# Two SyncE changes around the modulated stage: the rows of steps 61 and 62 copied from GpSimd's queue, and eight loads issued in turn with the stores

## The chip, the cores and the metric

The kernel runs on one core of one Trainium2 chip. A core has five engines that work side by side, each through its own list of instructions in order, and that wait for one another by semaphores: TensorE (PE, matmuls into PSUM; its weight loads are shown as PEld), VectorE (DVE), ScalarE (ACT), GpSimd (POOL) and SyncE (SP, which here only issues DMAs). SP, ACT and POOL can all issue DMAs, each through its own queue; the DMAs are carried out by 16 DMA engines that the queues share. The metric is device time in microseconds: 706.84 us, the median of 3 runs (706.7 to 707.31).

## The reference, cut to what matters

The input `x` has shape (128, 64, 256): a batch of B = 128, T = 64 steps and D = 256 features; `cond_1024` is (128, 256). Four residual layers follow one another, each with `cond` as its starting state:

```python
x = x + L0(x, cond)   # h = tanh(h @ Wh + x_t @ Wx + b), 64 steps
x = x + L1(x, cond)   # w = scale * weight * y, rows of w normalised;
                      # E = x.reshape(b, in_f, img_size)   (no transpose!)
                      # out = einsum('boi,bil->bol', w, E).reshape(b, img_size, out_f)
x = x + L2(x, cond)   # gated unit, 64 steps:
                      #   z = sigmoid([x_t, h] @ Wz + bz); r = sigmoid([x_t, h] @ Wr + br)
                      #   c = tanh([x_t, r * h] @ Wh + bh); h = (1 - z) * h + z * c
                      #   every 4th step the next state is tanh(h @ Wp + bp)
x = x + L3(x, cond)   # fused gates, 64 steps:
                      #   hidden, output = split(sigmoid([x_t, h] @ w_W + w_b))
                      #   mem = x_t @ wx_W + wx_b + hidden * (h @ wh_W + wh_b)
                      #   h = output * h + (1 - output) * tanh(mem)
```

In L1 the reshape lays the 64 x 256 values of one batch element out in another shape: the value of step t and feature 64q + l becomes row 4t + q, column l of E (256 rows, 64 columns). So one step of `x` becomes four rows of E, and E is complete only when the last step of L0 is there.

## The kernel before

**Stages.** The profile shows three. Until about 121 us L0's recurrence runs, one step each 1.8 us. From there to about 167 us the modulated layer L1 runs on TensorE. From 167 us to the end L2 and L3 run as one loop over t, L3 one step behind L2.

**L0.** TensorE adds each step's input part two steps ahead and then the part of the state; ACT takes the tanh (`hT`), and DVE adds it to the input, `X[:, t] += hT`, and counts `x1_ready` up by one (line 675). `X` stays in SBUF with features on the partitions.

**How E comes about.** E needs another layout: row 4t + q on a partition, all (l, b) along it. Groups of 4 steps are stored to the DRAM buffer `x1_rows` and loaded from it again, row by row, by SP's queue, two groups by ACT's. Only the last group (steps 60 to 63) has no time for a group's round trip:

- steps 60 and 61: SP stores each alone (`store_x1(.., 1, last_stored[j])`), and ACT loads it back (`load_e_step`, line 281), four rows of 32 KB.
- steps 62 and 63: copied within SBUF, without DRAM. `copy_rows` (line 268) waits for `x1_ready` and issues two DMAs, each from 64 partitions of X into one row of E (32 KB). SP copies both halves of step 62 and the first of step 63 (six DMAs), ACT the second half of step 63 (two).

All of these count up the semaphore `e_second`, which must reach `E_SECOND` before the second half of E is read.

**The modulated stage.** There are 32 pieces `i` of E: i = 0 to 15 are the first 128 rows (k = 0), i = 16 to 31 the last 128 rows (k = 1), 512 columns each. Each piece goes through a pipeline: DVE multiplies it by y into one of four `product` buffers (line 637, `modulate(i)`), ACT rounds that to half precision (`ey_high`, line 456), and POOL subtracts to get the low part (line 393). `modulate(i)` waits until POOL has done piece i - 4, since the product buffer is its own then; `modulate(16)` also waits for `e_second`. ACT's and POOL's lists hold pieces 0 to 12 between the last steps of L0, which is where POOL has idle time.

TensorE makes 32 output tiles (half m of the output features, column block g) from these: for each k two matmuls with the high part (`high(n, k)`) and one with the low part (`low(n, k)`). Of seven tiles (`AHEAD`) the k = 0 part is done before the last half of E is there. 20 matmuls on `ones` (40 records in the trace) stand as filler ahead of the last of these, in a fixed count. Then comes an order written out by hand: high(0), high(1), high(3), low(0), high(5), low(1), tile 2, ... for k = 1. Tile 2 needs the bank that tile 0 leaves, so it waits for `mod_ready` >= 1.

DVE multiplies each finished tile by the gain into one of four buffers `mod` (line 687, `evacuate(n)`) and SP stores it to the DRAM buffer `l1_rows` (`store_mod(n)`, line 323). `evacuate(n)` waits for the store of tile n - 4. Tile 20 completes the first half of the output rows (`HALF_DONE` = 21). Then SP waits for its stores and issues the loads of the first eight steps of L1's result (`load_l1`, line 330, 128 KB each), and after them the stores of tiles 21 to 31. TensorE starts the last stage after tile 29 and asks for `mod_ready` >= 28.

The last stage is one long loop in which TensorE has 144 matmuls of 128 columns in most steps, and some more where a state is propagated.

Of the kernel before, what the change touches and what calls it, by code (L numbers as in the profile page):

```python
# [14 lines left out]
KC = D // P  # L15
# [11 lines left out]
SLOTS = 8  # L27
MODS = 4
W_HIGH_AT = 24
E_FIRST = 32 * 4 + 16 * 4  # L30
E_SECOND = 32 * 4 + 16 * 3 + 16 * 2 + 16 * 8
SCALAR_LOADS = {58: 13, 61: 14}
TILES = [(0, 0), (0, 1)]
for _n in range(2, 7):
# [2 lines left out]
HALF_DONE = TILES.index((0, NG - 1)) + 1  # L37
# [12 lines left out]
def build_kernel(nc, a, out):  # L50
# [6 lines left out]
    with ctx:  # L57
# [3 lines left out]
        def sem(name):  # L61
            return ctx.enter_context(nc.semaphore(name))

        X = sb("X", [P, T, KC, B])
# [87 lines left out]
        last_stored = [sem(f"last_stored{i}") for i in range(2)]  # L152
        e_first = sem("e_first")
        e_second = sem("e_second")
        xmax_ready = sem("xmax_ready")
        squares_ready = sem("squares_ready")
        norm_sum = sem("norm_sum")
# [108 lines left out]
        def e_step_at(j):  # L266
            return 32 + 16 * j + 3

        def copy_rows(queue, j, c):
            t = T - GROUP + j  # L270
            queue.wait_ge(x1_ready, t + 1)
            for h in range(2):
                at = e_step_at(j) + 4 * (2 * c + h)
                queue.dma_start(E[at:at + 1, 1, :].rearrange("p (l b) -> p l b", b=B),  # L274
                                X[64 * h:64 * h + 64, t, c, :]).then_inc(e_second, 16)

        def load_e_step(queue, j):
            t = T - GROUP + j
            at = e_step_at(j)
            queue.wait_ge(last_stored[j], 16)  # L280
            queue.dma_start(E[at:at + 13:4, 1, :], x1_rows[4 * t:4 * t + 4, :]).then_inc(e_second, 16)
# [7 lines left out]
        @block.sync  # L289
        def _(sp):  # L290
            for i, (first, end) in enumerate(X_CHUNKS):
                if i == 1:
                    sp.dma_start(small[:, :], a["small"]).then_inc(small_loaded, 16)
                if i == 5:
                    half = Z0 + 6
                    sp.dma_start(W[:, 0:half * CW], a["w"][:, 0:half * CW]).then_inc(w_loaded[0], 16)
                    sp.dma_start(W[:, half * CW:], a["w"][:, half * CW:]).then_inc(w_loaded[1], 16)
                sp.dma_start(X[:, first:end, :, :], a["x"][:, first:end, :, :]).then_inc(x_loaded[i], 16)  # L298

            x1_t = x1_rows.rearrange("(n h) (l b) -> (h l) n b", h=2, b=B)  # L300

            def store_x1(first, count, done):
                sp.wait_ge(x1_ready, first + count)
                sp.dma_start(x1_t[:, KC * first:KC * (first + count), :],
                             X[:, first:first + count, :, :].rearrange("p t c b -> p (t c) b")).then_inc(done, 16)

            last = T // GROUP - 1
            for g in range(last):
                store_x1(GROUP * g, GROUP, x1_stored[g % 4])
                if 1 <= g <= 13:  # L310
                    if g == 9:
                        sp.wait_ge(w_lo_ready, CHUNKS)
                    load_e(sp, g - 1)
            for j in range(2):
                store_x1(GROUP * last + j, 1, last_stored[j])
            copy_rows(sp, 2, 0)
            copy_rows(sp, 2, 1)
            copy_rows(sp, 3, 0)

            def store_mod(n):  # L320
                m, g = TILES[n]
                sp.wait_ge(mod_ready, n + 1)
                sp.dma_start(l1_rows[m * P:(m + 1) * P, g * 512:(g + 1) * 512],
                             mod[:, n % MODS, :, :]).then_inc(mod_stored[n % MODS], 16)

            def load_l1(t):
                rows = l1_rows[4 * t:4 * t + 4, :].rearrange("(c h) (l b) -> (h l) c b", c=KC, b=B)
                if t >= SLOTS:
                    sp.wait_ge(x2_ready, t - SLOTS + 1)
                sp.dma_start(L1T[:, t % SLOTS, :].rearrange("p (c b) -> p c b", b=B), rows  # L330
                             ).then_inc(l1_loaded[t % SLOTS], 16)

            def wait_rows(count):
                for i in range(MODS):
                    sp.wait_ge(mod_stored[i], 16 * ((count - i + MODS - 1) // MODS))

            for n in range(HALF_DONE):
                store_mod(n)
            wait_rows(HALF_DONE)
            for t in range(SLOTS):  # L340
                load_l1(t)
            for n in range(HALF_DONE, 2 * NG):
                store_mod(n)

            def store_out(first, end):
                sp.wait_ge(x4_ready, end)
                sp.dma_start(out[:, first:end, :, :], X[:, first:end, :, :]).then_inc(stored, 16)

            for t in range(T):
                if t + SLOTS == T // 2:  # L350
                    wait_rows(2 * NG)
                if t + SLOTS < T:
                    load_l1(t + SLOTS)
                if t % GROUP == GROUP - 1 and t >= 2 * GROUP - 1:
                    store_out(t - 2 * GROUP + 1, t - GROUP + 1)
            for t in range(T - GROUP, T - 1):
                store_out(t, t + 1)
            sp.wait_ge(last_ready, 1)
            sp.dma_start(out[:, T - 1, :, :], X[:, T - 1, :, :]).then_inc(stored, 16)
            sp.wait_ge(stored, 16 * (T // GROUP - 1 + GROUP))  # L360

        @block.gpsimd
        def _(pool):
# [7 lines left out]
            for nth in range(REFINEMENTS):  # L371
                if nth:
# [16 lines left out]
            pool.partition_all_reduce(peak_all[:, XP:], peak[:, XP:], P, bass.bass_isa.ReduceOp.max  # L389
                                      ).then_inc(x_peak_shared, 1)  # L390
            for i in range(2 * NG):
                pool.wait_ge(ey_hi_ready, i + 1)
                pool.tensor_tensor(ey_part(i, 1), product[:, i % RINGS, :], ey_part(i, 0), ALU.subtract
                                   ).then_inc(ey_lo_ready, 1)
# [44 lines left out]
        def _(act):  # L439
# [33 lines left out]
                if t in EY_HI_AT:  # L473
                    ey_high(EY_HI_AT.index(t))
            load_e_step(act, 0)
            copy_rows(act, 3, 1)
            load_e_step(act, 1)

            def gate(dst, bank, func, column, b, ready):
                for f in range(KC):  # L480
# [8 lines left out]
            def scale_input(g):  # L489
                if g < T // GROUP - 1:  # L490
                    act.wait_ge(x1_stored[g % 4], 16 * (g // 4 + 1))
                else:
                    for stored_step in last_stored:
                        act.wait_ge(stored_step, 16)
                    act.wait_ge(e_second, E_SECOND)
                x = X[:, GROUP * g:GROUP * (g + 1), :, :].rearrange("p t c b -> p (t c b)")
                nc.scalar.activation(x, x, ACT.Copy, scale=scale[:, SA:SA + 1]).then_inc(x_scaled, 1)

# [37 lines left out]
        def _(dve):  # L536
# [91 lines left out]
            def modulate(i):  # L628
# [3 lines left out]
                    dve.wait_ge(e_first, E_FIRST)  # L632
                if i == NG:
                    dve.wait_ge(e_second, E_SECOND)
                if i >= RINGS:
                    dve.wait_ge(ey_lo_ready, i - RINGS + 1)
                nc.vector.tensor_tensor(product[:, i % RINGS, :].rearrange("p (l b) -> p l b", b=B),  # L637
# [91 lines left out]
            for t in range(T + 2):  # L729
                s, u = t - 1, t - 2  # L730
                h = state_into(t)
# [313 lines left out]
```

## Time and profile before

| | |
|---|---|
| median of 3 runs | 706.84 us (706.7 to 707.31) |
| the profiled execution: its own time | 706.5 us |
| span of its trace | 704.5 us |
| PE busy | 694.0 us, 99% of the span |
| DVE / ACT / POOL busy | 72% / 63% / 57% of the span |
| chain that ended last | 96% PE, 2% DMA, 1% SP's queue |

Times in the trace are microseconds from the start of the span; 2.0 us of the execution lie around the span. "Busy" counts an engine's own work. A queue's row (SPq, ACTq) shows how long a DMA's issue kept the queue, not how long its transfer took. The chain of waits is followed back from the last instruction: at each step to what released it. Where it runs over PE alone, PE had work without a break. TensorE's granted clock is full in nearly all of the 40 slices of the page.

### The profile page before, as it was taken

The numbers are of one execution on the slowest core, as the hardware profiler recorded it, in microseconds if no ns is written. First come the engines' busy times: TensorE is split into PE (matmuls) and PEld (weight loads), VectorE is DVE, ScalarE is ACT, GpSimd is POOL, SyncE is SP. The second block draws the span as 40 slices with busy tenths as digits, with TensorE's granted clock in tenths as the row PEclk, the third lists the DMA queues.
The fourth block names the chain that finished last, engine by engine and source line by source line (L and its number), as shares of the span: only waits on it lengthen the run. The fifth ranks groups of instructions, "written<-read, shape, count | busy, mean of one in ns | idle before, by whom it ended". The sixth has DMA issues, their size and how long they took to land.

```text
span 704.5 us, 25249 instructions
## 1 busy us (share of the span) xinstructions
PE 694.0 (99%) x10678; PEld 668.0 (95%) x10678; DVE 508.3 (72%) x1215; ACT 441.9 (63%) x1118; POOL 403.4 (57%) x500
## 2 busy tenths in 40 slices
PE   8999999999999999999999999999999999999995
PEld 8999999546999999999999999999999999999995
DVE  3696755585677777777777777777777777777775
ACT  2336455591666666766666676766666676666663
POOL 1400035652566666666666676667666666766663
PEclk9999999999999999999999999999999999999998
DMA  9975356356101011010101010101011010100010
GB/s 349 414 237 180 121 165 185 115 224 211 54 19 53 18 47 37 28 48 18 54 17 47 18 47 18 53 20 47 18 47 46 19 49 23 40 2 33 2 40 23
DMA packets 44304, 56.15 MB, mean 80 GB/s; under 512 B 2728, under 2 KB 36520, under 8 KB 43176
## 3 DMA queue, kind: packets, MB, share of 16 engines
q1 hardware_dynamic: 43376, 52.25, 21.2%
q10 hardware_dynamic: 816, 2.29, 1.1%
q8 instruction: 84, 1.38, 0.8%
q14 instruction: 28, 0.23, 0.1%
HBM read 29.37 MB, written 24.90 MB: 77 GB/s over the span
## 4 chain that ended last, share of the span: by engine, by line
PE 96%; DMA 2%; SPq 1%; DVE 0%; ACT 0%; issue 0%; POOL 0%; DVEq 0%; ACTq 0%
PE bank L814 96%; DMA X<-in_x 1%; DMA E<-X 1%; SPq L274 1%; ACT outT L481 0%; SPq L298 0%; POOL oh L428 0%; DVE mod L687 0%; DVE product L637 0%; ACT E L456 0%; POOL x_lo L431 0%; ACT hT L464 0%; DVE h L736 0%; DVE X L675 0%; DVE bank L742 0%
## 5 line engine op out<-in xcount | busy, mean ns | idle before, releaser
L814 PE MATMUL bank<-x_hi,W_hi 128*128 128x128 f16 x1536 | 220.5, 220 | 2.9 <-POOL x_lo L431 2.3
L814 PE MATMUL bank<-x_hi,W_lo 128*128 128x128 f16 x1536 | 220.5, 220 | 0.0
L814 PE MATMUL bank<-h_hi,W_hi 128*128 128x128 f16 x1340 | 185.6, 219 | 0.0
L814 PE MATMUL bank<-h_hi,W_lo 128*128 128x128 f16 x1340 | 185.6, 219 | 0.0
L814 PEld LDWEIGHTS bank<-x_hi,W_hi 128*128 128x128 f16 x1536 | 150.8, 98 | 3.8 <-POOL x_lo L431 2.5
L814 PEld LDWEIGHTS bank<-x_hi,W_lo 128*128 128x128 f16 x1536 | 150.8, 98 | 0.1
L814 PE MATMUL bank<-x_lo,W_hi 128*128 128x128 f16 x1536 | 148.9, 219 | 0.0
L481 ACT ACTIVATE bank<-bank,small,undo_sum 128x128 f32<-128x128 f32 x286 | 106.3, 430 | 48.8 <-PE bank L814 48.8
L814 PEld LDWEIGHTS bank<-h_hi,W_hi 128*128 128x128 f16 x1340 | 131.1, 98 | 0.0
L814 PEld LDWEIGHTS bank<-h_hi,W_lo 128*128 128x128 f16 x1340 | 131.1, 98 | 0.0
L814 PE MATMUL bank<-h_lo,W_hi 128*128 128x128 f16 x1340 | 129.7, 219 | 0.0
L404 POOL TENSOR_TENSOR x_lo<-X,x_hi 128x256 f16<-128x256 f32 x64 | 42.9, 671 | 113.3 <-ACT x_hi L487 113.3
L814 PEld LDWEIGHTS bank<-x_lo,W_hi 128*128 128x128 f16 x1536 | 102.3, 98 | 0.0
L481 ACT ACTIVATE cT<-bank,small,undo_sum 128x128 f32<-128x128 f32 x128 | 51.6, 453 | 73.7 <-PE bank L814 73.7
L424 POOL TENSOR_TENSOR X<-X,h 128x256 f32<-128x256 f32 x64 | 61.4, 959 | 50.3 <-DVE h L723 50.3
L814 PEld LDWEIGHTS bank<-h_lo,W_hi 128*128 128x128 f16 x1340 | 88.3, 98 | 0.9
L464 ACT ACTIVATE hT<-bank,small 128x128 f32<-128x128 f32 x128 | 40.0, 363 | 62.9 <-PE bank L814 62.9
L481 ACT ACTIVATE outT<-bank,small,undo_sum 128x128 f32<-128x128 f32 x128 | 51.6, 453 | 34.1 <-PE bank L814 34.1
L814 PE MATMUL bank<-X,w 128*128 128x128 f32 x512 | 67.7, 275 | 0.9 <-DMA X<-in_x 0.9
L814 PE MATMUL bank<-hT,w 128*128 128x128 f32 x504 | 66.7, 275 | 0.3 <-ACT hT L464 0.3
L481 ACT ACTIVATE hidT<-bank,small,undo_sum 128x128 f32<-128x128 f32 x128 | 51.6, 454 | 20.8 <-PE bank L814 20.8
L814 PEld LDWEIGHTS bank<-X,w 128*128 128x128 f32 x512 | 62.3, 192 | 1.1 <-DMA X<-in_x 1.1
(105 smaller groups left out, 1334.3 us busy)
## 6 DMA issues: line engine op xcount, KB each, us to landing
l_rows<-mod SPq DMA_DIRECT2D x32, 256.0 KB, 2.0
L1T<-l_rows SPq DMA_DIRECT2D x64, 128.0 KB, 2.1
x_rows<-X SPq DMA_DIRECT2D x15, 512.0 KB, 3.4
out_x<-X SPq DMA_DIRECT2D x15, 512.0 KB, 2.7
X<-in_x SPq DMA_DIRECT2D x3, 2048.0 KB, 25.1
E<-x_rows SPq DMA_DIRECT2D x16, 256.0 KB
E<-x_rows SPq DMA_DIRECT2D x5, 512.0 KB
E<-in_w SPq DMA_DIRECT2D x1, 1792.0 KB, 16.4
```

Source lines behind the costliest of these rows:

```text
L274: queue.dma_start(E[at:at + 1, 1, :].rearrange("p (l b) -> p l b", b=B), X[64 * h:64 * h + 64, t, c, :]).then_inc(e_second, 16)
L404: pool.tensor_tensor(x2_lo[:, t % 2, :], flat(X[:, t, :, :]), x2_hi[:, t % 2, :], ALU.subtract).then_inc(x2_lo_ready, 1)
L424: pool.tensor_tensor(flat(X[:, t, :, :]), flat(X[:, t, :, :]), h2[:, t % 2, :], ALU.add).then_inc(x3_ready, 1)
L464: nc.scalar.activation(hT[:, t % 4, f, :], banks[t % 3 * 2 + f][:, 0:B], ACT.Tanh, bias=b0[:, f:f + 1], scale=1.0).then_inc(rnn_h[f], 1)
L481: last = nc.scalar.activation(dst[:, f * B:(f + 1) * B], bank[:, f * B:(f + 1) * B], func, bias=b[:, f:f + 1], scale=undo_sum[:, column:co ...
L814: return nc.tensor.matmul(dst, lhsT, rhs, start=start, stop=True, skip_group_check=True)
```

## The change

Steps 61 and 62 are both copied within SBUF by POOL's queue: eight DMAs of 32 KB, placed in POOL's list between its low parts 11 and 12, counted by a semaphore of their own (`e_by_pool`) for which `modulate(16)` and the last `scale_input` also wait. ACT's load of step 61 from DRAM is gone, and so are SP's four copies of step 62. SP keeps the first half of step 63 and ACT the second. Step 61 is still stored to `x1_rows`, which nobody reads now.

In the second place, SP issues only the first two loads of `L1T` before it goes on with the stores, and then one load after each of the next six stores.

```diff
-E_SECOND = 32 * 4 + 16 * 3 + 16 * 2 + 16 * 8
+E_SECOND = 32 * 4 + 16 * 3 + 16 + 16 * 4
+E_POOL = 16 * 8
...
-        def copy_rows(queue, j, c):
+        def copy_rows(queue, j, c, landed):
...
-                                X[64 * h:64 * h + 64, t, c, :]).then_inc(e_second, 16)
+                                X[64 * h:64 * h + 64, t, c, :]).then_inc(landed, 16)
...
-            copy_rows(sp, 2, 0)
-            copy_rows(sp, 2, 1)
-            copy_rows(sp, 3, 0)
+            copy_rows(sp, 3, 0, e_second)
...
-            for t in range(SLOTS):
+            for t in range(2):
                 load_l1(t)
             for n in range(HALF_DONE, 2 * NG):
                 store_mod(n)
+                if n - HALF_DONE + 2 < SLOTS:
+                    load_l1(n - HALF_DONE + 2)
...
             for i in range(2 * NG):
+                if i == 12:
+                    for j in (1, 2):
+                        for c in range(KC):
+                            copy_rows(pool, j, c, e_by_pool)
                 pool.wait_ge(ey_hi_ready, i + 1)
...
             load_e_step(act, 0)
-            copy_rows(act, 3, 1)
-            load_e_step(act, 1)
+            copy_rows(act, 3, 1, e_second)
...
                     act.wait_ge(e_second, E_SECOND)
+                    act.wait_ge(e_by_pool, E_POOL)
...
                     dve.wait_ge(e_second, E_SECOND)
+                    dve.wait_ge(e_by_pool, E_POOL)
```

The list of POOL before, from the second reduction to the first residual of the last stage (a bare `ISA` row is a library or configuration instruction; `E<-product,E` is the low part):

```order
L389 ISA peak_all<-peak 128x2 [waits x_peak]
L393 ISA
L393 TENSOR_TENSOR E<-product,E 128x512 [waits ey_hi_ready] x32
L399 TENSOR_TENSOR X<-X,L1T 128x256 [waits l1_loaded0,x_scaled]
L404 TENSOR_TENSOR x2_lo<-X,x2_hi 128x256 [waits x2_hi_ready]
```

and now:

```order
L391 ISA peak_all<-peak 128x2 [waits x_peak]
L399 ISA
L399 TENSOR_TENSOR E<-product,E 128x512 [waits ey_hi_ready] x12
L276 DMA E<-X 1x64x128 [waits x1_ready]
L276 DMA E<-X 1x64x128
L276 DMA E<-X 1x64x128 [waits x1_ready]
L276 DMA E<-X 1x64x128
L276 DMA E<-X 1x64x128 [waits x1_ready]
L276 DMA E<-X 1x64x128
L276 DMA E<-X 1x64x128 [waits x1_ready]
L276 DMA E<-X 1x64x128
L399 TENSOR_TENSOR E<-product,E 128x512 [waits ey_hi_ready] x20
```

The eight DMAs stand ahead of 20 of the 32 low parts, with no other instruction between them.

SP's list before, from the last stores of x1 to the end of the modulated stage (`x_rows<-X` is the store of one step, `l_rows<-mod` that of a tile, `L1T<-l_rows` the load of a step):

```order
L304 DMA x_rows<-X 128x2x128 [waits x1_ready] x2
L274 DMA E<-X 1x64x128 [waits x1_ready]
L274 DMA E<-X 1x64x128
L274 DMA E<-X 1x64x128 [waits x1_ready]
L274 DMA E<-X 1x64x128
L274 DMA E<-X 1x64x128 [waits x1_ready]
L274 DMA E<-X 1x64x128
L323 DMA l_rows<-mod 128x512 [waits mod_ready] x21
L330 DMA L1T<-l_rows 128x2x128 [waits mod_stored2,mod_stored3,mod_stored1,mod_stored0]
L330 DMA L1T<-l_rows 128x2x128 x7
L323 DMA l_rows<-mod 128x512 [waits mod_ready] x11
```

and now, cut after the second of the six pairs of a store and a load:

```order
L306 DMA x_rows<-X 128x2x128 [waits x1_ready] x2
L276 DMA E<-X 1x64x128 [waits x1_ready]
L276 DMA E<-X 1x64x128
L323 DMA l_rows<-mod 128x512 [waits mod_ready] x21
L330 DMA L1T<-l_rows 128x2x128 [waits mod_stored2,mod_stored3,mod_stored1,mod_stored0]
L330 DMA L1T<-l_rows 128x2x128
L323 DMA l_rows<-mod 128x512 [waits mod_ready]
L330 DMA L1T<-l_rows 128x2x128
L323 DMA l_rows<-mod 128x512 [waits mod_ready]
L330 DMA L1T<-l_rows 128x2x128
```

Four copies are gone from SP, and the store of tile 21 stands behind two loads where it stood behind eight.

## Rows read from the trace of the kernel before

**Rows 1.** Chain that ended last, 120 us on: start, duration, what.

```profile
125.18 4.74 DMA E<-X
...
129.94 0.70 DVE product L637
...
130.66 0.64 ACT E L456
...
133.47 0.70 DVE mod L687
...
134.22 32.50 PE bank L814 x149
...
177.39 514.37 PE bank L814 x9192
```

**Rows 2.** SP's timeline: start, duration, issues.

```profile
121.40 4.41 SPq L274 DMA_DIRECT2D E<-X  x6
...
157.96 4.52 SPq L330 DMA_DIRECT2D L1T<-l_rows  x8
162.52 0.47 SPq L323 DMA_DIRECT2D l_rows<-mod  x1
```

**Rows 3.** Line 274, the copies: issue in ns, least/median/most.

```profile
L274 SPq DMA_DIRECT2D E<-X x6: 532/615/1169, 121.4 to 125.2; - x6
```

**Rows 4.** ACT's timeline, 122 to 128 us.

```profile
124.20 0.64 ACTq L281 DMA_DIRECT2D E<-x_rows  x1
```

**Rows 5.** DMA packets by queue, 127.75 to 128.00 us: packets, MB, share.

```profile
q10 hardware_dynamic: 4, 0.13, 122.4%
```

**Rows 6.** POOL's timeline, 117 to 141 us.

```profile
117.84 1.16 POOL L393 TENSOR_TENSOR E<-product,E 128x512 f16<-128x512 f32 x1 [0.62 <-ACT E L456]
121.41 1.16 POOL L393 TENSOR_TENSOR E<-product,E 128x512 f16<-128x512 f32 x1 [2.41 <-ACT E L456]
125.65 3.38 POOL L393 TENSOR_TENSOR E<-product,E 128x512 f16<-128x512 f32 x3 [3.08 <-ACT E L456]
131.37 6.85 POOL L393 TENSOR_TENSOR E<-product,E 128x512 f16<-128x512 f32 x6 [2.33 <-ACT E L456]
```

**Rows 7.** DVE's timeline, last steps of L0.

```profile
119.16 0.42 DVE L675 TENSOR_TENSOR X<-X,hT 128x256 f32<-128x256 f32 x1 [0.76 <-ACT hT L464]
...
122.40 0.45 DVE L675 TENSOR_TENSOR X<-X,hT 128x256 f32<-128x256 f32 x1 [1.03 <-ACT hT L464]
```

**Rows 8.** Line 637: a piece on DVE, ns least/median/most.

```profile
L637 DVE TENSOR_TENSOR product<-E,bank x32: 673/679/686, 94.5 to 150.4; 128x512 f32<-128x512 f32 x32
```

**Rows 9.** Line 393: a piece on POOL, the same columns.

```profile
L393 POOL TENSOR_TENSOR E<-product,E x32: 1156/1161/1343, 96.4 to 153.5; 128x512 f16<-128x512 f32 x32
```

**Rows 10.** PE's timeline around the arrival of E.

```profile
130.38 0.38 PE L814 MATMUL bank<-E,w_hi 128*128 128x512 f16 x1
131.34 0.39 PE L814 MATMUL bank<-E,w_hi 128*128 128x512 f16 x1 [0.58 <-ACT E L456]
...
132.98 0.59 PE L814 MATMUL bank<-E,w_hi 128*128 128x512 f16 x2
...
133.70 0.91 PE L814 MATMUL bank<-E,w_hi 128*128 128x512 f16 x2
```

**Rows 11.** DVE's timeline, the tiles behind the eight loads.

```profile
160.35 0.69 DVE L687 TENSOR_TENSOR mod<-bank,gain 128x512 f32<-128x512 f32 x1 [0.60 <-PE bank L814]
165.24 2.56 DVE L687 TENSOR_TENSOR mod<-bank,gain 128x512 f32<-128x512 f32 x4 [4.21 <-DMA l_rows<-mod]
```

**Rows 12.** DMA issues of the page: count, KB each, us to landing.

```profile
l_rows<-mod SPq DMA_DIRECT2D x32, 256.0 KB, 2.0
```

**Rows 13.** PE's timeline at the end of the modulated stage.

```profile
166.34 0.38 PE L814 MATMUL bank<-E,w_hi 128*128 128x512 f16 x1
167.27 0.22 PE L814 MATMUL bank<-x_hi,W_hi 128*128 128x128 f16 x1 [0.56 <-issue]
```

**Rows 14.** POOL's timeline, ahead of the first reduction.

```profile
41.21 0.44 POOL L386 PARTITION_ALL_REDUCE peak_all<-peak  x1 [5.70 <-issue]
```

More of the change, by code:

```diff
@@ L154, in build_kernel @@
         e_second = sem("e_second")
+        e_by_pool = sem("e_by_pool")
         xmax_ready = sem("xmax_ready")
```

## The prediction
> **What bounds the kernel now.** I read the chain of waits first [rows 1]. From 134.22 us it lies on TensorE for 32.50 us, and after the start of the last loop for another 514.37 us up to 692 us: there the chain is matmuls without a break. So a microsecond gained before the last loop is a microsecond off the total, and nothing that the change does inside the loop can give one. Two breaks of TensorE lie before it, and each part of the change touches one.
>
> The first is at the arrival of E's second half. The chain runs from the last of SP's copies (issued 125.18, landed 4.74 later) over DVE's product (129.94, 0.70), ACT's rounding (0.64) to a matmul. TensorE's own timeline [rows 10] shows its last matmul of earlier work at 130.38 and that one at 131.34; with a pitch of 0.22 us it could have gone on at 130.60, so it lost 0.74 there. It then goes on in short pieces: low(0) at 132.98, where the six matmuls ahead of it at 0.22 from 130.60 would have put its start at 131.9, and low(1) at 133.70. Then tile 2 waits for DVE's evacuation of tile 0 (133.47, 0.70) and starts at 134.22. The second break is at 166.34 to 167.27 [rows 13]: 0.93 from matmul to matmul, or 0.71 over the pitch. The view calls it "issue", but DVE's timeline names it [rows 11]: the tile ahead of the gap ends at 161.04, then DVE stands 4.21 us for a store, then it does four tiles from 165.24 at 0.64 each. TensorE asks for 28 tiles; the third of those four is tile 27, done at 165.24 + 3 x 0.64 = 167.2.
>
> **Part A, the loads and the stores.** In SP's timeline [rows 2] the eight loads hold the queue from 157.96 to 162.52 (0.565 each), and only then comes the store of tile 21, for which evacuate(25) waits: 162.52 to 165.24 is 2.7 from issue to use, the page's median landing being 2.0 [rows 12]. Now two loads go ahead: the store is issued at 157.96 + 1.13 = 159.1 and has landed by 161.8. The stores of tiles 22 and 23 follow at 160.2 and 161.4 (a load between each two), and land by 162.9 and 164.1. TensorE finishes a tile of six matmuls every 1.3 us (32.50 / 149 = 0.218 each), tile 24 at 160.3, so tiles 25 to 27 at 161.6, 162.9, 164.2. DVE follows within 0.1, and tile 27 is evacuated at 164.9, 1.6 us ahead of need. The gap closes: **-0.71**. The cover is that margin: had stores and loads together a landing of 4.3 in place of 2.7, the gap would come back. Loads 2 to 7 come later, the last at about 166; the steps that need them are some 8 us apart in the loop (514.37 for most of 64 steps), and POOL's first residual needs only load 0, which is issued as before. So nothing is given back there. At worst the part is worth 0 (the gap stays), at best 0.71.
>
> **Part B, what goes.** SP's first copy starts at 121.40 and its six take 4.41 [rows 2]; the last pair, of step 63, now starts when step 63 is there, 122.40 + 0.45 [rows 7], and is issued by 124.1, where it was 125.8. ACT's load of step 61 (124.20, 0.64, [rows 4]) goes too, and with it something less visible: its four packets of 32 KB. In the quarter microsecond from 127.75 the queue q10 has 4 packets with 122.4% of 16 engines [rows 5], which is 4.9 us of engine time or 1.22 us for each, and the last copy's packets come only behind them. Without them the last copy's 4.74 from issue to landing is 3.5 at most, and issued at 123.5 it lands at 127.0. So what ACT and SP still carry is no longer late. Next come two other limits, the filler and POOL.
>
> The filler is a fixed count. Even with E there, TensorE is at 130.60 before it can start high(0), low(0) is done at 132.3, tile 0 is evacuated at 133.1. So part B gives at most 134.22 - 133.08 = **1.14**, with all else on time.
>
> **Part B, what comes.** POOL's list is in order, so the eight issues stand ahead of low part 12 and of every later one. Low part 11 ends at 117.84 + 1.16 = 119.00 [rows 6]; step 61 is in X at 119.16 + 0.42 = 119.58 [rows 7], so the first four start at 119.6, the other four not before 121.4. With g for one issue on POOL, its queue is free at F = 119.6 + 8g (for g over 0.45). Low part 12 ran at 121.41 before, and 13 to 15 were done by 129.1, ahead of the arrival. Now 12 to 17 have to be done one behind another at 6.85 / 6 = 1.14 [rows 6]: low part 16 is done at F + 5.7, low part 17 at F + 6.85. TensorE's low(0) waits for the first, its low(1) for the second, and tile 2 starts at F + 7.1. Against 134.22 that is F - 127.1. Up to F = 126.0 the filler hides it all (-1.14); beyond that each further microsecond of F costs one. Behind tile 2 the demand is lower (six matmuls or 1.3 us a tile, one low part of POOL per two tiles), so nothing more is added.
>
> No row shows a DMA issued by POOL. The nearest are the same copies on SP, 0.532 to 1.169, median 0.615 [rows 3]. Those are my two ends: F = 123.9 gives -1.14, F = 129.0 gives +1.9. Between ends so far apart I scale: for the same piece of work POOL needs 1.161 where DVE needs 0.679 [rows 8, 9], 1.7 times as long, and 1.7 x 0.615 is an estimate of **g = 1.05**. It is nearer to the upper row. Then F = 128.0 and part B is **+0.9**. The landing of POOL's last copy, issued at 126.95, may take 3.0 until this is late (129.94 was the start of the product before); with 3.5 the product starts at 130.5, low(0) at 133.5, still not behind POOL's 133.75. With 4.74, as before, it would be 131.7 and low(0) at 134.8, another 1.0.
>
> The Trainium skill has figures for the issue ("DMA: Bandwidth & Descriptors", section "Latency and other measured facts"): about 0.6 us to the first byte for a DMA issued from SP or ACT, about 1 us from GpSimd, where a program on its cores writes the descriptors. The trace agrees on the first with the 0.615 of the issues [rows 3]; of the second nothing is in it. Taken as g = 1.0, the page would make F 127.6, part B +0.5 and the total 0.2 lower than before, an estimate by that page and not my sum.
>
> **Sum.** -0.71 + 0.9 = +0.2. The profiled execution took 706.5, its span being 704.5 and 2.0 lying around it; the median of the runs is 706.84. So 706.7 for such an execution, and 707.0 as a median.
>
> **The rivals.** With +-0.2% being 1.41 us, about the least that a measurement of this kernel can tell, the cases part at g, as the total is F - 127.1 - 0.71.
>
> 1. *No difference* (g from 0.86 to 1.21, total between -1.4 and +1.4): 42%. For it: the estimate from the rows of one piece on both engines.
> 2. *Faster: POOL's issue is as cheap as SP's.* At g = 0.735 (the mean of SP's six, 4.41 / 6) F is 125.5 and both gaps close: -1.14 - 0.71 = -1.85, so 705.0. For it: POOL is idle between 119.0 and 121.4 and again before 125.65 or so, and six of SP's rows lie mostly near 0.6. Against: it needs F below 126.45, and a cheap issue on a processor that is slower at all else. 26%.
> 3. *Slower: POOL's queue becomes the bound.* The place is low parts 12 to 17; the price is 8g; it decides from g = 1.21. With twice the median of SP less a little, g = 1.2 is reached; with 1.5, F = 131.6 and the total is +3.8, 710.6. DVE's products 16 to 19 then wait for POOL too, since each takes over the buffer of low parts 12 to 15. TensorE idles in pieces for 3 us and more at 131 to 136; its granted clock is full there before, and a fall of it would come on top. For it: the ends of rows 3, and POOL's slowness. A first use on POOL can also be dear: ahead of its first reduction there are 5.70 us of "issue" [rows 14], which lies on a library instruction; the order of instructions shows none around the new DMAs, which speaks against that price. 32%, of which 4 of a price of this last kind.
> 4. *The change does not do what it says in part A* (the gap at 166.3 stays, since landings grow with loads and stores mixed): it adds 0.71 to whatever case holds, and alone makes 707.7. 10%, shared among the cases above.
>
> **How the numbers follow.** The forecast is case 1, 707.0, with a range of its own from 705.4 to 708.3. The range should reach down to case 2 whole (705.0, a tenth less for spread) and up into case 3 to g = 1.46: 704.8 to 710.3. Faster by over 0.2%: 26%; within 0.2%: 42%; slower: 32%.
>
> **What would show it.** Right or wrong, step by step: the mean of POOL's DMA issues against 1.05; POOL's low part 12 starting at 128.0, low part 13 at 129.1; the product of piece 16 no later than 130.5, with the wait ahead of it named as POOL's rather than SP's DMA; low(0) of TensorE at 133.75 and tile 2 at 135.1; DVE's wait of 4.21 us for a store gone, and TensorE going from tile 29 into the last loop with a matmul pitch and no gap. The prediction is wrong if g lies outside 0.86 to 1.21, if a DMA issued by POOL takes over 4 us to land, if TensorE's granted clock falls around 131 us, or if mixed stores and loads hold tile 27 past 166.5.

## The result, and the profile after

The changed kernel takes 704.58 us (median of 22 runs, 702.31 to 706.3) against 706.40 us for the kernel before in the same sessions; the ratio is 0.9969, with a 95% interval of 0.9961 to 0.9977. That is 2.2 us less by the ratio (1.6 to 2.8); the two medians differ by 1.8. The forecast was 707.0 us and "no difference", with a range from 704.8: the measured time is 0.2 us below the range, and the interval of the ratio lies wholly beyond -0.2%. What happened is the case that the prediction priced as its second, "POOL's issue is as cheap as SP's", at -1.85 us. (That case stood at 705.0 because it was counted from 706.84; the kernel before took 706.40 in these sessions, and 706.40 - 1.85 is 704.55.)

The chain of waits of the changed kernel, from the last steps of L0 on (start, duration, what):

```profile
119.13 0.50 ACTq L266
...
120.15 11.68 PE bank L821 x76
...
131.92 0.70 DVE mod L694
132.62 0.05 issue
132.67 42.46 PE bank L821 x293
175.13 0.01 issue
175.13 514.39 PE bank L821 x9192
```

The copies and DVE's product [rows 1] are off the chain: TensorE runs from 120.15 to 131.83 without a wait for E, only tile 0's evacuation remains ahead of tile 2, and the second break [rows 13] has gone into one stretch of 42.46 us. GpSimd's and DVE's timelines show the copies and the arrival:

```profile
117.01 1.16 POOL L399 TENSOR_TENSOR E<-product,E 128x512 f16<-128x512 f32 x1 [0.63 <-ACT E L462]
119.07 4.48 POOL L276 DMA_DIRECT2D E<-X  x8 [0.90 <-DVE X L682]
123.56 4.51 POOL L399 TENSOR_TENSOR E<-product,E 128x512 f16<-128x512 f32 x4
...
121.94 0.42 DVE L682 TENSOR_TENSOR X<-X,hT 128x256 f32<-128x256 f32 x1 [1.03 <-ACT hT L470]
...
127.73 2.48 DVE L644 TENSOR_TENSOR product<-E,bank 128x512 f32<-128x512 f32 x4 [4.77 <-DMA E<-X]
```

Eight issues in 4.48 us are 0.56 each, where the sum had 1.05. All times below are counted from the moment when step 63 is in X (122.85 before [rows 7], 122.36 here), since that moment itself moves by a microsecond from profile to profile with the arrival of the first input. The product of piece 16 starts 5.37 us after it (7.09 before [rows 1]), tile 2 starts 10.31 after it (11.37 before). The first is 1.72 earlier, the second 1.06: the filler takes up the rest. The last matmul of tile 29 and the first of the last loop, in TensorE's timeline:

```profile
164.79 0.38 PE L821 MATMUL bank<-E,w_hi 128*128 128x512 f16 x1
165.00 0.22 PE L821 MATMUL bank<-x_hi,W_hi 128*128 128x128 f16 x1
```

0.21 where it was 0.93 [rows 13]. It closed with almost nothing to spare. SyncE issues the stores of tiles 21 and 23 and DVE evacuates tile 27, which waits for the store of tile 23:

```profile
158.41 0.34 SPq L323 DMA_DIRECT2D l_rows<-mod  x1
...
160.30 0.56 SPq L323 DMA_DIRECT2D l_rows<-mod  x1
```

```profile
164.20 0.69 DVE L694 TENSOR_TENSOR mod<-bank,gain 128x512 f32<-128x512 f32 x1 [1.15 <-DMA l_rows<-mod]
```

From issue to use the store of tile 23 took 3.90 us, and tile 27 was ready at 164.89, 0.11 ahead of the last loop's first matmul.

So the profile accounts for 1.06 + 0.72 = 1.8 us of the 2.2. The two spans differ by 3.7 us, and the rest of that is not the change: the first input landed 0.83 earlier, L0 took 0.34 longer from there, and the last 72 matmuls took 4.21 in place of 5.67 (last section).

### The profile page after: what moved, and what is told of

It reads as the page before. It is cut to its first block, busy times and chain, and to the rows that moved or that the text cites. A ratio compares the mean times of both kernels' runs of the same rounds, so it can differ in the third digit from the quotient of the medians.

```text
span 700.8 us, 25253 instructions
## 1 busy us (share of the span) xinstructions
PE 691.7 (99%) x10678; PEld 666.7 (95%) x10678; DVE 508.7 (73%) x1215; ACT 442.6 (63%) x1118; POOL 407.8 (58%) x508
## 4 chain that ended last, share of the span: by engine, by line
PE 97%; DMA 1%; DVE 0%; ACT 0%; POOL 0%; SPq 0%; issue 0%; ACTq 0%; DVEq 0%
PE bank L821 97%; DMA X<-in_x 1%; DMA x_rows<-X 1%; ACT outT L486 0%; ACT hT L470 0%; SPq L300 0%; POOL oh L434 0%; DVE mod L694 0%; POOL x_lo L437 0%; ACTq L266 0%; DVE h L743 0%; DVE X L682 0%; DVE bank L749 0%; DVE X L753 0%; SPq L295 0%
```

## The experiments

**The two parts apart.** The first (e1) puts the edit of the loads, below, into the kernel before; the second (e2) takes it out of the changed kernel, so that only the copies by GpSimd's queue are left:

```diff
-            for t in range(SLOTS):
+            for t in range(2):
                 load_l1(t)
             for n in range(HALF_DONE, 2 * NG):
                 store_mod(n)
+                if n - HALF_DONE + 2 < SLOTS:
+                    load_l1(n - HALF_DONE + 2)
```

> The kernel before with the second change alone: two loads of L1T ahead of the store of tile 21, the other six each behind a store. Theory 1 (the two parts are independent and each closes one break of TensorE): in the trace TensorE goes from its last matmul of tile 29 to the first of the last loop in 0.22 us where it took 0.93; tile 2 starts as long after X of step 63 as before (134.22 - 122.85 = 11.37 us); the time falls by 0.71 us, ratio 0.9990. Theory 2 (the whole gain of 2.2 us comes from less crowding on SP's queue or from fewer bytes, not from the two breaks): a fall of other size, over 1.2 us or none, with the gap open or the end of the loop moved.

> The changed kernel with the loads again all eight ahead of the store of tile 21: only the copies by GpSimd's queue are left of the change. Theory 1: tile 2 starts 10.3 us after X of step 63 (11.37 before), the gap of 0.93 us at the end of the modulated stage is back, the time falls by 1.1 us, ratio 0.9984. Theory 2: the time falls by the whole 2.2 us or by nothing.

Measured: loads alone 0.9989 (0.9977 to 1.0001), copies alone 0.9984 (0.9971 to 0.9996). In the chain of the first, TensorE goes from tile 2 into the last loop without a wait that the chain counts (0.35 us from matmul to matmul, where it was 0.93), and tile 2 is late as before (11.26 after step 63):

```profile
130.74 0.70 DVE product L639
...
135.02 42.59 PE bank L816 x293
```

In the chain of the second, tile 2 is early (10.30) and the break is back, 0.98 us of "issue" where it was 0.56 [rows 13]:

```profile
132.54 32.50 PE bank L819 x149
165.04 0.98 issue
166.02 10.12 PE bank L819 x144
```

The two ratios add up to 0.9973, with the 0.9969 of both within the intervals. So the two parts add up, each by about what its break was. The first interval touches 1, so the part's 0.7 us rests on the trace more than on the times.

**Which of the removed transfers was late.** In these two, GpSimd copies one step only; in the first (e3) ACT's load of step 61 is back, in the second (e4) SP's four copies of step 62 are:

```diff
-                    for j in (1, 2):
+                    for j in (2,):          # e3; e4: (1,)
...
+            load_e_step(act, 1)             # e3, after copy_rows(act, 3, 1, e_second)
...
+            copy_rows(sp, 2, 0, e_second)   # e4, ahead of copy_rows(sp, 3, 0, e_second)
+            copy_rows(sp, 2, 1, e_second)
```

> The changed kernel, but only step 62 is copied by GpSimd's queue (four DMAs); step 61 takes the way of before, stored by SyncE and loaded by ScalarE's queue from DRAM in four packets of 32 KB. Theory 1a (the load of step 61 was as late as SyncE's copies were, since it is issued at about 124 us, needs 3.5 us to its packets and 1.2 us for them): the product of piece 16 starts 6.6 us or more after X of step 63 (7.09 before, 5.37 in the changed kernel) and tile 2 starts 10.6 us or more after it; the time is 0.3 us or more above the changed kernel, ratio to the kernel before about 0.9976. Theory 1b (only the six copies on SyncE's queue were late; the load was hidden): the product starts as in the changed kernel, 5.4 us after X of step 63, and the ratio is 0.9970.

> The changed kernel, but only step 61 is copied by GpSimd's queue (four DMAs); step 62 is copied by SyncE as before, so that its queue has six copies again, the last issued some 2.3 us after X of step 63. ScalarE's load of step 61 is gone as in the changed kernel. Theory 1a: the last copy no longer finds packets of 32 KB in its way and lands within 3.5 us of its issue, so the product of piece 16 starts 5.8 to 6.2 us after X of step 63; that is still ahead of what TensorE's filler hides (6.4), so tile 2 starts 10.3 to 10.4 us after X of step 63 as in the changed kernel and the ratio is 0.9970 to 0.9975. Theory 1b (the queue of SyncE alone was late): the product starts 7 us after X of step 63 as before, tile 2 at 11.3, ratio 0.9990.

Measured: 0.9978 (0.9967 to 0.9989) for the first, and DVE's timeline names the load from DRAM as what it waited for:

```profile
122.05 0.43 DVE L683 TENSOR_TENSOR X<-X,hT 128x256 f32<-128x256 f32 x1 [1.03 <-ACT hT L470]
129.37 2.48 DVE L645 TENSOR_TENSOR product<-E,bank 128x512 f32<-128x512 f32 x4 [6.30 <-DMA E<-x_rows]
```

That is 6.89 after step 63, nearly as late as before, with tile 2 at 11.17. In this profile the load of step 61 landed last, as theory 1a says. How much of the loss it causes is not shown: kernels without that load had the product at 6.82 and 7.09 (e5 and e8 below), and the ratio's interval overlaps that of the changed kernel.

The second gave 0.9988 (0.9974 to 1.0001), near theory 1b's 0.9990, and its trace has something that neither theory had. DVE's and GpSimd's timelines:

```profile
122.52 1.41 DVE L684 TENSOR_TENSOR X<-X,hT 128x256 f32<-128x256 f32 x1 [1.03 <-ACT hT L472]
```

```profile
122.47 1.17 POOL L401 TENSOR_TENSOR E<-product,E 128x512 f16<-128x512 f32 x1
```

The add that puts step 63 into X takes 1.41 in place of 0.43: with four issues in place of eight ahead of it, low part 12 started on GpSimd 0.05 us before the add, and the add ended 0.29 us after that low part. The Trainium skill has this as a rule ("SBUF — State Buffer", section "Who interferes with whom"): a DVE instruction with two inputs in SBUF contends with a GpSimd instruction that reads SBUF. The trace agrees, with 1.41 against 0.43. In the kernel before the two overlap by 0.17 us only (GpSimd from 121.41 to 122.57, the add from 122.40 [rows 6, 7]) and the add takes 0.45; in the changed kernel GpSimd's low part 12 starts at 123.56, after the add.

That late add is not what held E up, though. SP's timeline has the six copies without a gap, and the chain of waits ends with the last of them:

```profile
121.52 4.62 SPq L276 DMA_DIRECT2D E<-X  x6
```

```profile
124.91 0.59 SPq L276
...
125.54 4.01 DMA E<-X
```

SP's queue was busy with step 62 until 124.86, and the copies of step 63 were issued at 124.91 and 125.54, 0.98 and 1.61 us after the add had ended (123.93). Only ACT's two copies started a microsecond later for it, and they were issued before SP's last. Counted from the late add the product starts at 5.65 and tile 2 at 9.93; counted from 122.95, when an add of 0.43 would have ended, they start at 6.63 and 10.91, between the values of theory 1a and of theory 1b. So SP's queue of six copies was late by itself too, and tile 2 lost 0.60 of its gain of 1.06. One profile of each kernel does not split the loss between the two transfers more finely.

**What GpSimd's queue would cost if it were slow.** Two (e5) and six (e6) more instructions stand between the copies and low part 12. F is, as in the prediction, the moment when GpSimd is free for low part 12:

```diff
+                    for nth in range(2):    # e5; e6: range(6)
+                        if nth:
+                            pool.wait_ge(pad_done, nth)
+                        pool.tensor_tensor(flat(w1sq[:, :, :]), flat(w1T[:, :, :]), flat(w1T[:, :, :]), ALU.mult
+                                           ).then_inc(pad_done, 1)
```

> The changed kernel with two more instructions on GpSimd between its eight copies and its low part 12 (each 128 x 512, about 1.1 us, into a buffer that nobody reads any more). In the changed kernel GpSimd is free for low part 12 at 123.56, 1.20 us after X of step 63. Theory 1 (the prediction's rule with the size of an issue mended: tile 2 starts at F + 7.1 or at the end of filler and evacuation, 10.31 us after X of step 63, whichever is later): F is 1.20 + 2.3 = 3.5 after X of step 63, F + 7.1 = 10.6, so tile 2 starts 0.3 us later than in the changed kernel and the ratio to the kernel before is 0.9973. Theory 2 (GpSimd's place in the list costs from the first microsecond, since the products wait for its low parts): 2.3 us later, ratio 1.0001.

> The same with six such instructions on GpSimd: F is 1.20 + 6.8 = 8.0 us after X of step 63. Theory 1: tile 2 starts at F + 7.1 = 15.1 after X of step 63, 4.8 us later than in the changed kernel, ratio to the kernel before about 1.0037; this is what an issue of 1.4 us would have cost. Theory 3 (TensorE's long waits also let its granted clock fall): 2 us or more on top, with a granted clock under 1 in the stretch from 130 to 145 us.

Measured: two 0.9971 (0.9960 to 0.9982), six 1.0036 (1.0023 to 1.0049; four runs). With two, F was 3.73 after step 63 and F + 7.1 = 10.8, and tile 2 started at 11.10, held by the arrival of E (product at 6.82) and not by GpSimd. With six, F was 8.02, the rule gives 15.1, and tile 2 started at 15.38. So at 3.73 GpSimd's queue cost nothing with E this late, and at 8.02 it set the pace; with E as early as in the changed kernel the rule puts the edge at 10.3 - 7.1 = 3.2. With six, the products wait for GpSimd by name, and the granted clock fell in the stretch (the columns are stretch, length, busy of PE, PEld, DVE, ACT, POOL, granted clock, DMA share, GB/s):

```profile
132.29 0.69 DVE L650 TENSOR_TENSOR product<-E,bank 128x512 f32<-128x512 f32 x1 [8.72 <-POOL E L405]
...
130.00:135.00 5.00, 2.22 (x9) 0.55 (x8) 1.96 (x3) 1.26 (x2) 5.00 (x5) 0.79 0.00 0
135.00:140.00 5.00, 4.92 (x13) 1.39 (x12) 3.28 (x6) 2.55 (x4) 5.00 (x6) 0.52 0.14 52
```

0.52 is near the lower of the two levels (1.2 of 2.4 GHz), after 2.78 us in which TensorE had stood still. Theory 3 was right that it falls and wrong about the price of 2 us or more: the last loop started 5.63 us later after step 63 than in the changed kernel (48.27 against 42.64), 0.8 more than theory 1's 4.8. That the ratio still came out as theory 1 gave it, 1.0036 against 1.0037, does not speak against the 0.8, as its interval is 0.9 us either way.

**Is GpSimd's queue needed at all?** In e7 SP issues ten copies, ACT two, GpSimd none:

```diff
-                    for j in (1, 2):
-                        for c in range(KC):
-                            copy_rows(pool, j, c, e_by_pool)
...
+            for j in (1, 2):
+                for c in range(KC):
+                    copy_rows(sp, j, c, e_second)
             copy_rows(sp, 3, 0, e_second)
```

> The changed kernel without GpSimd's queue: SyncE copies steps 61 and 62 too, so that it issues ten copies, ScalarE two; the load of step 61 from DRAM is gone. Theory 1 (what counts is when the last issue leaves a queue and how long it takes to land): SyncE issues from 120.0 on at 0.62 us each and ends at about 126.3, the last copy lands 2.5 to 3.5 us after its issue, the product of piece 16 starts 6.0 to 6.6 us after X of step 63, at the edge of what the filler hides, and tile 2 starts 10.3 to 10.6 after it; ratio 0.9970 to 0.9975, so that GpSimd's queue is hardly needed once the load of step 61 is gone. Theory 2 (GpSimd's queue is needed): the product starts 7.1 us after X of step 63 or later, tile 2 at 11.4 or later, ratio 0.9985 or above.

Measured: 0.9996 (0.9985 to 1.0006), product 7.04 after step 63, tile 2 11.32. Theory 1 took 0.62 an issue; SP's timeline has ten in 7.70, the last of them out at 128.5:

```profile
120.83 7.70 SPq L274 DMA_DIRECT2D E<-X  x10
```

So the queue is needed: a third sequencer for twelve issues in the last microseconds of L0. This kernel has the new order of loads and stores too, and yet the break ahead of the last loop was 0.58 from matmul to matmul, so it had only part of the gain of that order.

**The filler.** The changed kernel with 16 in place of 20 filler matmuls (e8):

```diff
-                    for _ in range(20):
+                    for _ in range(16):
```

> The changed kernel with 16 in place of 20 filler matmuls. In the changed kernel the rounded piece 16 is ready at about 129.1 us and TensorE takes it up at 130.14, behind the filler. Theory 1 (the filler's fixed count is now what sets the start of the second half): four matmuls at 0.23 us less bring high(0) forward by 0.9, of which the pace of ScalarE and DVE takes some back; tile 2 starts 9.6 to 9.8 us after X of step 63 (10.31 in the changed kernel), the time falls by another 0.6 us, ratio to the kernel before 0.9961. Theory 2 (GpSimd's low parts or the landing already bind): nothing moves, ratio 0.9969. Theory 3 (with less filler TensorE's granted clock falls): the time rises, with a granted clock below 1 about 130 us.

Measured: 0.9966 (0.9954 to 0.9977), no difference from the changed kernel. In its profile E came 7.09 after step 63, not 5.37, with the same copies:

```profile
129.58 2.48 DVE L644 TENSOR_TENSOR product<-E,bank 128x512 f32<-128x512 f32 x4 [6.50 <-DMA E<-X]
```

With E that late less filler can bring nothing. (The profiled execution took 705.63 us, one of the slowest of its twelve with a median of 704.03, so how often E comes so late is not shown by it.) So the arrival is not the fixed number that the theories had taken from one profile. Where the granted clock stayed full, one rule fits the profiles: tile 2 starts at the later of 10.3 us after step 63 (20 fillers), the product's start + 4.28, and F + 7.1. (In e4 the late add shifts the moment from which the first term counts.) The middle term gives 11.37, 11.26, 11.17, 11.10, 11.37 and 11.32 for the kernel before, e1, e3, e5, e8 and e7, to the hundredth what the traces have.

**What sets the arrival.** GpSimd copies step 60 too (e9), in place of the store, and of ACT's load in four packets of 32 KB; then the same with 14 (e10) and with 10 fillers (e11):

```diff
-                    for j in (1, 2):
+                    for j in (0, 1, 2):
...
-            for j in range(2):
-                store_x1(GROUP * last + j, 1, last_stored[j])
...
-            load_e_step(act, 0)
```

> The changed kernel, but step 60 is copied by GpSimd's queue as well (twelve copies in all, steps 60 to 62); the stores of steps 60 and 61 to DRAM and ScalarE's load of step 60 (four packets of 32 KB) are gone. Theory A (four of the 16 DMA engines are held by the four 32 KB packets from about 123 us on, and the shares of all copies on those four land last, in a group of their own after a pause of 1 us or more: in the kernels so far the product of piece 16 started 5.4, 5.9, 6.8 and 7.1 us after X of step 63): without those packets there is no late group, every copy's packets come together, and the product starts 4.0 to 4.8 us after X of step 63, in this kernel and in any profile of it. With 20 fillers tile 2 then starts 10.3 us after X of step 63, ratio to the kernel before 0.9966 to 0.9970. Theory B (the late group is made by GpSimd's software queue or by the number of copies): twelve copies make it later, the product starts 6 us or more after X of step 63.

> The same with 14 in place of 20 filler matmuls. Theory A: with the data there by 4.8 us after X of step 63, the filler is what binds, so six matmuls at 0.23 us less bring tile 2 forward until GpSimd's low parts bind (F + 7.1, with F about 2.2 us after X of step 63): tile 2 starts 9.2 to 9.5 us after it, ratio to the kernel before 0.9953 to 0.9956, 1 us under the changed kernel. Theory B: the arrival binds, tile 2 starts 10.3 us or more after X of step 63, ratio 0.9967 or above.

> The same with 10 filler matmuls. Theory A: GpSimd's low parts 12 to 17 bind from 14 fillers on, so nothing more is gained: tile 2 at 9.2 to 9.5 us after X of step 63, ratio as with 14. If the granted clock of TensorE falls in the longer pause ahead of high(0), the time rises by 1 us or more.

Measured: 1.0003 (0.9989 to 1.0017), 1.0010 (0.9995 to 1.0025), 1.0015 (1.0003 to 1.0028). Theory A fell. The pause before the last packets was gone, but the product started 8.05 after step 63 in e9, 8.27 in e10 and 6.76 in e11, where the theory had 4.0 to 4.8. GpSimd's twelve issues take 6.52 us, and a copy of its queue needs 5.7 from issue to landing in e9 (4.2 with eight in the changed kernel, 4.9 in e8). Less filler then only lengthens TensorE's standstill, and it ended in a lower clock, 0.66 from 130 to 135 us in e11, 0.86 and 0.80 in e10:

```profile
132.68 0.39 PE L816 MATMUL bank<-E,w_hi 128*128 128x512 f16 x1 [3.09 <-ACT E L460]
...
130.00:135.00 5.00, 2.32 (x7) 0.66 (x8) 2.48 (x4) 2.42 (x4) 2.45 (x4) 0.86 0.00 0
135.00:140.00 5.00, 5.00 (x20) 2.03 (x19) 4.29 (x7) 3.23 (x4) 4.33 (x4) 0.80 0.33 123
```

Theory B named two causes. To part them, SP copies step 60, early and with a free queue, again with 20 (e12) and with 14 fillers (e13); and the changed kernel ran once more as it is (e14).

```diff
-                store_x1(GROUP * last + j, 1, last_stored[j])
+            copy_rows(sp, 0, 0, e_second)
+            copy_rows(sp, 0, 1, e_second)
...
-            load_e_step(act, 0)
```

> The changed kernel, but step 60 is copied within SBUF by SyncE's queue, which has nothing else to do from 117 to 122 us (four issues), in place of the store to DRAM and ScalarE's load in four packets of 32 KB; the stores of steps 60 and 61 are gone. GpSimd copies steps 61 and 62 as in the changed kernel. Theory C (16 copies are too many for the DMA engines, whoever issues them: in the run with GpSimd's twelve copies their packets ended 6.5 us after X of step 63): the product of piece 16 starts 7 us or more after X of step 63, ratio to the kernel before 0.998 or above. Theory D (GpSimd's queue of twelve was the late one, its last issue leaving at 125.2 and each of its copies landing 5.7 us after issue; the DMA engines have room before 122 us): the product starts 4.3 to 5.5 us after X of step 63 with no late group of packets, tile 2 at 10.3, ratio 0.9966 to 0.9970.

> The same with 14 in place of 20 filler matmuls. Theory D: the filler binds, so tile 2 starts 9.0 to 9.6 us after X of step 63, ratio 0.9953 to 0.9960. Theory C: the arrival binds, tile 2 starts 11.3 us or more after X of step 63, ratio 0.998 or above, and TensorE's longer pause may let its granted clock fall.

> The changed kernel as it is, for a second look at the arrival of E in it. Five profiles of kernels with the same copies gave 5.4, 5.9, 6.8, 7.0 and 7.1 us from X of step 63 to the product of piece 16. Theory E (the arrival varies from execution to execution by some 1.5 us, as a late group with a quarter of the packets comes early or late): another value between 5.3 and 7.2, ratio to the kernel before 0.9965 to 0.9975. Theory F (the arrival is fixed for this program): 5.4 again.

Measured: 0.9970 (0.9961 to 0.9979) with the product at 6.74 and tile 2 at 11.02; 0.9981 (0.9966 to 0.9997) with the product at 6.65 and tile 2 at 10.93; and for the changed kernel 0.9950 (0.9935 to 0.9965), product at 5.57, tile 2 at 10.30. On the arrival both C (7 or more) and D (5.5 or less) missed; the ratio of e12 is D's, that of e13 is C's. The changed kernel's second profile lies close to its first (5.37), so it does not part E from F, and its ratio is lower than E had. The number of copies alone does not decide: SP's four were over by 121.5 in e12, and e8 was later than e12 with four copies fewer. GpSimd's queue has eight in both e12 and e14, and yet its copies landed after 5.8 in one and 4.2 in the other. What differs is the time of a packet. The DMA queues of e12 and then of e14 between 124.5 and 126 us (queue: packets, MB, share of 16 engines):

```profile
q0 software_dynamic: 68, 0.07, 60.2%
q10 hardware_dynamic: 66, 0.03, 31.7%
q1 hardware_dynamic: 75, 0.03, 25.7%
...
```

```profile
q0 software_dynamic: 67, 0.07, 24.5%
q10 hardware_dynamic: 88, 0.03, 13.1%
q1 hardware_dynamic: 71, 0.03, 12.5%
```

About as many packets of about the same size (209 against 226) took 117.6% against 50.1% of the 1.5 us on 16 engines, 135 ns each against 53 (share x 24 us / packets). The window starts 1.12 us after step 63 in e12 and 1.84 after it in e14; that is not the reason, as a window of e14 at the same distance gives 55. What makes them slow in one execution or program and not in the next stays open: e5 and e8, with the same copies as e14, had the product at 6.82 and 7.09, later than e12, and e2 at 5.90. So does the role of the 32 KB packets: a quarter of the packets of the copies came in a group of their own where they were there, but removing them brought nothing. A load of step 60 in small packets alone was not tried. No version was clearly faster than the changed kernel.

## Why the prediction was wrong, point by point

- **What bounds the kernel: right.** Two breaks ahead of the last loop, of 0.74 and more and of 0.71, and nothing inside the loop: 514.37 us before [rows 1] and 514.39 after.
- **Part A: right in mechanism and gain, wrong in its margin.** The store of tile 21 was issued at 158.4 instead of behind eight loads, DVE's wait of 4.21 us fell apart into five waits of 0.3 to 1.4, and the gap closed for 0.72 (sum: 0.71). But the prediction gave tile 27 1.6 us to spare from a landing of 2.7 for each store; with loads between them the store of tile 23 took 3.90 from issue to use, and 0.11 was left. (That tile 27 was ready at 164.9, as forecast, is chance: the whole stage runs 1.55 us earlier in this profile.) In three of the other profiles with the new order tile 27 came late: the step from matmul to matmul was 0.35 in e1, 0.58 in e7 and, all of the break, 0.97 in e11, where rival 4 came true. TensorE's timeline there:

```profile
166.97 0.38 PE L816 MATMUL bank<-E,w_hi 128*128 128x512 f16 x1
167.94 0.22 PE L816 MATMUL bank<-x_hi,W_hi 128*128 128x128 f16 x1 [0.59 <-issue]
```

- **Part B, what goes: right as a limit, too sure as a time.** The limit was 1.14, measured 1.06. That both removed transfers were late has support: in e3 the load of step 61 was the last to land, in e4 SP's last copy. That the load's large packets held back the copies behind them is not shown by any run. And "issued at 123.5 it lands at 127.0" treated the landing as a number; with the same copies the product started between 5.37 and 7.09 after step 63 in five profiles, and where E comes late the part is worth next to nothing (e8's profile: tile 2 at 11.37, as before).
- **Part B, what comes: the step that failed.** The term 8g was mis-sized. It stood at 8 x 1.05 = 8.4 us and is 4.48 us (0.56 each; 0.86 for the first, 0.52 for the others). The 1.05 was SP's 0.615 [rows 3] scaled by the 1.7 that GpSimd needs longer than DVE for a piece of arithmetic [rows 8, 9]. The time of arithmetic on 128 x 512 elements was no guide to the issue of a DMA; the row of the same copy on SP, read as it was, would have given -1.85 against the measured -2.2. F came out 1.2 us after step 63 instead of 5.2, and the third rival, GpSimd's queue as the bound, needed more than twice as much (1.21). A second term was short: a copy of GpSimd's queue was given 3.0 us to land and took 4.2 in the median and up to 4.9. It cost nothing, as the last one was issued at 123.0 and not at 126.95.
- **The rule F + 7.1: right within 0.3 us.** With F made late it gave 15.1 for tile 2 and the trace 15.38, at a lower clock (e6); at F = 3.73 there was no cost (e5).
- **The figure of the first byte.** The Trainium skill ("DMA: Bandwidth & Descriptors", section "Latency and other measured facts") gives about 1 us to the first byte of a DMA from GpSimd. The prediction set it beside the time that an issue holds its queue, as it set the 0.6 us of SP beside the 0.615 of [rows 3]; these are two different times, and the second is 0.52 here for GpSimd. As a time to the first packet the figure is short here: the first of GpSimd's packets starts about 2.9 us after the first issue.
- **The remainder.** 1.8 us are accounted for in one profile, against 2.2 by the ratio, with an interval that holds both, and 1.8 by the medians. e14's 0.9950 (0.9935 to 0.9965) only just overlaps that; how often E is early and how often the clock holds at the end (below) can differ between sessions, and this was not settled.

## What to carry to other kernels

For the issue of a DMA by an engine that has issued none yet, the row of the same DMA on another queue was the better estimate here than a scaled one; let the range be wide until a run shows it. Ask of each transfer in a group that must be complete how late it is: here two kinds were late, and with either left in place tile 2 came late again. When loads and stores are mixed, allow for later landings (3.90 us against 2.7 here), and ask how much margin is left. A gain behind a fixed filler is capped by the filler, and less filler pays only if the data's arrival is steady; here it was not, and with twelve copies on GpSimd's queue the shorter filler cost clock instead.

## What the runs showed of the hardware that was not expected

- GpSimd's issue of a copy of 64 x 512 bytes within SBUF holds its queue 0.52 us, less than SP's median of 0.615 [rows 3]. From issue to landing it takes 4.1 to 5.8 us in the median, by profile (4.1 in e2, 5.8 in e12).
- An add of 0.43 us on DVE took 1.41 beside a subtraction of 1.17 on GpSimd that had started 0.05 before (e4).
- The end of the kernel has two lengths. The last 72 matmuls of TensorE took 5.67 before and 4.21 in the changed kernel, with the same instructions, and the granted clock of the stretches is what differs. The chain and the stretches, before and then after:

```profile
694.07 5.67 PE bank L814 x72
...
695.00:700.00 5.00, 4.73 (x66) 4.55 (x63) 1.86 (x6) 1.03 (x3) 1.92 (x3) 0.78 0.09 30
```

```profile
691.84 4.21 PE bank L821 x72
...
690.00:695.00 5.00, 3.16 (x57) 3.17 (x58) 2.65 (x6) 1.66 (x6) 4.15 (x5) 1.00 0.02 4
695.00:700.00 5.00, 1.03 (x19) 0.86 (x16) 2.65 (x7) 2.08 (x6) 0.00 (x0) 1.00 0.16 52
```

  Over 16 profiles it was 4.21 in six (the changed kernel both times, e3, e6, e11, e13) and 5.67 to 5.83 in ten. These 1.5 us, 0.2%, are a good part of the spread of every kernel here (the kernel before: 703.6 to 709.5), and a comparison of two single profiles can show them as a gain that no edit made.
